# Cross-attention by pairs of heads, with a first pass for the maxima and the scores formed already turned

### What does this kernel compute?

```python
kv = concatenate([ctx_4096, norm(x)])              # 4352 rows of 1024
q = rms_norm(norm(x) @ Wq, q_norm_w)               # 32 heads of 128, 256 rows
k = rms_norm(kv @ Wk, k_norm_w)                    # 8 key heads of 128
v = kv @ Wv                                        # 4 query heads share one key head
scores = einsum('bhgqd,bhkd->bhgqk', q, k) / sqrt(128)
out = einsum('bhgqk,bhkd->bhgqd', softmax(scores), v)
x = x + out @ Wo
```

### Which lines change?

Two query heads of one key head (512 rows in all) are handled together, in 16 pairs of 17 steps; the loop is written out. For each pair a first pass forms high-by-high scores with the query rows on the partitions (17 units of two 512-column products), and VectorE reduces them to a maximum per row. The negated maxima are spread over partitions by a product with a diagonal matrix, which gives `shift`. The scores are then formed turned (keys on the partitions, 512 query rows as columns): `shift` is added by a product over 32 partitions with a matrix of 1/32, then come the three passes. ScalarE applies the exponential to the same two banks three times: to the high part, to a copy of 768 columns for GpSimd, and in place in PSUM. VectorE makes the low part and adds up 256 columns; GpSimd adds up 768 columns. The sums over partitions are formed by a product with ones, and VectorE inverts them in eight pieces. The low keys have one buffer, the high keys two, and the products with the values have 512 columns. The first four heads of the projection come after the last step.

```diff
+    PAIRS = HEADS // 2
     STEPS = KEY_TILES // 2
-    UNITS = 2 * CHUNKS
+    TOTAL = PAIRS * STEPS
+    UNITS = 17
+    WIDE = 2 * ROWS
+    PIECES = 8
+    POOLED = WIDE + ROWS
+    def units_at(G):
+        if G < 4:
+            return [n for n in (UNITS + 2 * G, UNITS + 2 * G + 1) if n < TOTAL]
+        return [G + 21] if G + 21 < TOTAL else []
+    def s_bank(G):
+        return 2 * (G % 2)
+    def o_bank(g):
+        return 4 + g % 2
         @block.tensor
+            def unit(n):
...
+                wait(eng, s_mx, n if n >= UNITS else n - 3)
+                bank = unit_bank(n)
...
+                    for half in range(2):
+                        at = (2 * cp + half) * BANK
+                        mm = eng.matmul(ps[:, bank + half, :], queries[:, g % 3, 0, qt * P:(qt + 1) * P],
+                                        keys_hi[j % 2][:, at:at + BANK], start=True, stop=True)
+            def scores(G):
...
+                wait(eng, s_acc, G - 1)
+                for i in range(2):
+                    eng.matmul(ps[:, s_bank(G) + i, :], share_r[32 * i:32 * (i + 1), :],
+                               shift[32 * i:32 * (i + 1), g % 2, :], start=True, stop=False)
+                for i in range(2):
+                    at = slice((2 * s + i) * P, (2 * s + i + 1) * P)
+                    for keys, part in ((keys_hi[j % 2], 0), (keys_hi[j % 2], 1), (keys_lo, 0)):
+                        mm = eng.matmul(ps[:, s_bank(G) + i, :], keys[:, at], queries[:, g % 3, part, :],
+                                        start=False, stop=(keys is keys_lo))
+                mm.then_inc(s_s, 1)
+            def weigh(G):
...
+                eng.wait_ge(s_acc, G + 1)
+                for i in range(2):
+                    for n, (v, part) in enumerate(PASSES):
+                        probs = (probs_hi[:, G % 3, :], probs_lo[:, G % 2, :])[part]
+                        mm = eng.matmul(ps[:, o_bank(g), :], value_parts[:, v, 2 * s + i, :],
+                                        probs[:, i * WIDE:(i + 1) * WIDE], ...)
+                mm.then_inc(s_pv, 1)
+            for n in range(UNITS):
+                unit(n)
+            spread(0)
+            for G in range(TOTAL):
+                g, s = G // STEPS, G % STEPS
+                scores(G)
+                for n in units_at(G):
+                    unit(n)
+                if s == SPREAD_AT and g + 1 < PAIRS:
+                    spread(g + 1)
+                if s == SUMS_AT and g > 0:
+                    spread_sums(g - 1)
+                if G > 1:
+                    weigh(G - 2)
+            weigh(TOTAL - 2)
+            weigh(TOTAL - 1)
+            eng.wait_ge(s_acc, TOTAL)
+            project(0, 0)
+            project(0, 1)
+            spread_sums(PAIRS - 1)
+            project(1, 0)
+            project(1, 1)
         @block.scalar
+            def exponentials(G):
+                rows = ps[:, s_bank(G):s_bank(G) + 2, :]
+                eng.wait_ge(s_s, G + 1)
+                wait(eng, s_pv, G - 2)
+                eng.activation(probs_hi[:, G % 3, :].rearrange("p (i n) -> p i n", n=WIDE), rows, ACT.Exp)
+                wait(eng, s_pacc, G - 2)
+                eng.activation(pooled[:, G % 3, :], rows.rearrange("p i n -> p (i n)")[:, 0:POOLED], ACT.Exp).then_inc(s_pp, 1)
+                eng.wait_ge(s_pp, G + 1)
+                eng.activation(rows, rows, ACT.Exp).then_inc(s_p, 1)
         @block.vector
+            def maximum(n):
...
+                    eng.tensor_reduce(part_max[:, g % 2, qt, cp:cp + 1],
+                                      ps[:, bank:bank + 2, :].rearrange("p b n -> p (b n)"), AX.X,
+                                      ALU.max).then_inc(s_mx, 1)
+            def low_probs(G):
+                eng.wait_ge(s_p, G + 1)
+                wait(eng, s_pv, G - 1)
+                eng.tensor_tensor(probs_lo[:, G % 2, :]..., ps[:, s_bank(G):s_bank(G) + 2, :],
+                                  probs_hi[:, G % 3, :]..., ALU.subtract)
+            def accumulate(G):
+                mine = acc[:, g % 2, POOLED:2 * WIDE]
+                rows = ps[:, s_bank(G) + 1, ROWS:WIDE]
...
+                    eng.wait_ge(s_acc, G)
+                    eng.tensor_tensor(mine, rows, mine, ALU.add).then_inc(s_acc, 1)
+            def invert(g, n):
...
+                eng.reciprocal(inverse[:, at], ps[:, o_bank(g), at]).then_inc(s_rc, 1)
+            for G in range(TOTAL):
+                for n in units_at(G):
+                    maximum(n)
+                low_probs(G)
+                accumulate(G)
+                if g > 0 and INVERT_AT <= s < INVERT_AT + PIECES:
+                    invert(g - 1, s - INVERT_AT)
         @block.gpsimd
+            def accumulate(G):
+                eng.wait_ge(s_pp, G + 1)
...
+                    eng.wait_ge(s_pacc, G)
+                    eng.tensor_tensor(mine, mine, pooled[:, G % 3, :], ALU.add).then_inc(s_pacc, 1)
```

More of the change, by code:

```diff
@@ L156, in banks @@
     def banks(self, t):
-        return slice(0, 2) if t == 0 else slice(2, 6, 3)
+        return slice(2 * t, 2 * t + 2)
     def product(self, eng, ps, par, t, g, start, stop):
         for n, (s, m) in enumerate(PASSES):
-            for half, bank in enumerate(((0, 1), (2, 5))[t]):
+            for half, bank in enumerate((2 * t, 2 * t + 1)):
                 mm = eng.matmul(ps[:, bank, :], self.outT[:, par, g, s, t * P:(t + 1) * P],
@@ L383, in _ @@
                 eng.wait_ge(s_vst[n], 16 * TILES)
[L384 to L387, removed]
+            shared.load_queries(eng, q_scratch, 0)
+            for n in range(2):
+                shared.load_keys(eng, k_scratch, 0, n)
+            shared.load_queries(eng, q_scratch, 1)
         @block.gpsimd
@@ L742, in cross_attention @@
+    minus_max = core.sbuf("minus_max", [P, 2, 4], stack=own)
+    s_q, s_hi, s_ost = shared.s_q, shared.s_hi, shared.s_ost
+    s_lo = [core.sem(f"x_keys_lo_loaded{n}") for n in range(3)]
+    s_val = [core.sem(f"x_values_loaded{n}") for n in range(3)]
+    s_ones = core.sem("x_ones")
+    s_unit = core.sem("x_max_products")
+    s_mx = core.sem("x_unit_max")
+    s_fm = core.sem("x_minus_max")
     s_diag = core.sem("x_diagonal")
     s_bc = core.sem("x_spread_product")
-    s_spread = core.sem("x_spread")
@@ L745, in cross_attention @@
[L745 to L770, removed]
@@ L783, in store @@
[L783 to L787, removed]
+    s_shift = core.sem("x_shift")
+    s_s = core.sem("x_scores")
+    s_pp = core.sem("x_probs_pooled")
+    s_p = core.sem("x_probs")
+    s_acc = core.sem("x_probs_lo_and_sums")
+    s_pacc = core.sem("x_summed_by_pool")
+    s_sum = core.sem("x_sums_folded_and_split")
@@ new lines, in cross_attention, with unit_bank, by_tile @@
+    s_pv = core.sem("x_pv")
+    s_ev = core.sem("x_o_evacuated")
+    s_sm = core.sem("x_sums_spread")
+    s_rc = core.sem("x_inverse_pieces")
+    s_out = core.sem("x_o_normed_and_split")
+    def s_bank(G):
+        return 2 * (G % 2)
+    def o_bank(g):
+        return 4 + g % 2
+    def unit_bank(n):
+        return 6 if n >= UNITS else (6, 0, 2, 4)[n % 4]
+    ones_wide = core.ones[:, :].unsqueeze(1).broadcast_to([P, WIDE // P, P])
+    def by_tile(ap):
+        return ap.rearrange("p (t n) -> p t n", n=P)
@@ L789, in cross_attention, with store @@
+    def store(eng, g):
+        eng.wait_ge(s_out, 3 * g + 3)
+        for n in range(2):
+            eng.dma_start(o_scratch[:, 2 * g:2 * g + 2, n, :],
+                          o_part[:, n, :].bitcast(F32).rearrange("p (h r) -> p h r", r=ROWS)).then_inc(s_ost, 16)
     with nc.Block() as block:
@@ new lines, in load_values @@
+            def load_values(j, n):
+                a, b = THIRDS[n]
+                wait(eng, s_pv, STEPS * (2 * j - 1) + b // 2)
+                eng.dma_start(value_parts[:, :, a:b, :].bitcast(F32), v_scratch[j, :, :, a:b, :]).then_inc(s_val[n], 16)
+            for n in range(3):
+                load_lo(0, n)
+                load_values(0, n)
+                if n == 0:
+                    shared.load_queries(eng, q_scratch, 2)
+            for n in range(2):
+                shared.load_keys(eng, k_scratch, 1, n)
@@ new lines, in _ @@
+            for g in range(PAIRS):
+                j = g // 2
+                more = g % 2 and j + 1 < KV_HEADS
+                for n in range(3):
+                    if n == 2 and g > 0:
+                        store(eng, g - 1)
+                    if more:
+                        load_lo(j + 1, n)
+                        load_values(j + 1, n)
+                    if g == PAIRS - 1 and n < 2:
+                        eng.wait_ge(s_s, STEPS * (PAIRS - 2))
+                        eng.wait_ge(s_unit, TOTAL)
+                        out.load_weights(eng, 0, n)
+                eng.wait_ge(s_s, STEPS * (g + 1))
+                if g + 3 < PAIRS:
+                    shared.load_queries(eng, q_scratch, g + 3)
+                if g % 2 and j + 2 < KV_HEADS:
+                    for n in range(2):
```

(192 more changed lines are left out.)

361 lines of the change are left out of this document (95 added, 266 removed).

### Where does the old version spend its time?

One profiled execution on the slowest core, in us unless ns is written; L12 is line 12 of the kernel. 1 busy time (PEld: TensorE's weight loads), 2 busy tenths in 40 slices (PEclk: granted clock), 3 DMA queues, 4 the chain that ended last, 5 costly groups with the idle time before them and its releaser, 6 DMA issues. The chain is left out here.

```text
span 2299.0 us, 35269 instructions
## 1 busy us (share of the span) xinstructions
PE 2183.8 (95%) x12710; PEld 1893.9 (82%) x12710; DVE 1207.0 (53%) x2404; ACT 1039.0 (45%) x2188; POOL 162.8 (7%) x136
## 2 busy tenths in 40 slices
PE   7999999999999996999999999999999999998789
PEld 6778888888888885899989989898898999876567
DVE  6832222222222221777767766676676777645654
ACT  5521111111111111566666666566666666732543
POOL 2500000000000000000000000000000000000100
PEclk9999999999999998999999999999999999999899
DMA  7834343434444344332240322214032230384242
GB/s 242 289 128 137 92 137 99 131 107 123 115 115 123 106 128 129 132 92 93 65 130 15 123 69 92 94 42 137 27 110 81 79 106 10 115 302 162 76 68 92
DMA packets 232946, 259.38 MB, mean 113 GB/s; under 512 B 26256, under 2 KB 180112, under 8 KB 232752
## 3 DMA queue, kind: packets, MB, share of 16 engines
q1 hardware_dynamic: 232752, 256.85, 35.8%
HBM read 167.69 MB, written 89.13 MB: 112 GB/s over the span
## 5 line engine op out<-in xcount | busy, mean ns | idle before, releaser
L1025 DVE TENSOR_TENSOR probsT_part<-psum,probsT_part 128x512 fp32r<-128x512 f32 x544 | 375.5, 690 | 326.3 <-ACT probsT_part L967 326.1
L877 PE MATMUL psum<-keysT_parts,queries 128*128 128x512 f32 (+1 forms) x1728 | 487.0, 407 | 21.9 <-PEq L303 21.9
L902 PE MATMUL psum<-probsT_part,values_parts 128*128 128x256 f32 x3264 | 494.3, 287 | 10.6 <-DVE probsT_part L1025 10.6
L902 PEld LDWEIGHTS psum<-probsT_part,values_parts 128*128 128x128 f32 x3264 | 455.1, 190 | 57.1 <-DVE probsT_part L1025 19.7
L967 ACT ACTIVATE probsT_part<-psum 128x512 fp32r<-128x512 f32 x544 | 324.3, 596 | 357.1 <-PE psum L889 357.1
L959 ACT ACTIVATE scores<-scores,minus_max 128x512 f32<-128x512 f32 (+1 forms) x576 | 398.5, 692 | 35.1 <-DVE minus_max L1019 35.1
L445 PE MATMUL psum<-wv_part,key_rowsT_part 128*128 128x512 f32 x1632 | 378.6, 391 | 2.7 <-DVE kT_out_parts L612 2.7
L445 PE MATMUL psum<-wk_part,key_rowsT_part 128*128 128x512 f32 x1632 | 379.1, 391 | 0.0
L1012 DVE TENSOR_SCALAR_CACHE_REDUCE scores<-psum 128x512 f32<-128x512 f32 (+1 forms) x576 | 364.3, 652 | 24.2 <-PE psum L877 24.1
L445 PEld LDWEIGHTS psum<-wv_part,key_rowsT_part 128*128 128x128 f32 x1632 | 308.3, 189 | 67.6 <-DVE kT_out_parts L612 3.2
L445 PEld LDWEIGHTS psum<-wk_part,key_rowsT_part 128*128 128x128 f32 x1632 | 303.8, 188 | 61.6
(11 more groups left out here) (153 smaller groups left out, 1503.8 us busy)
## 6 DMA issues: line engine op xcount, KB each, us to landing
v_scratch<-v_out_parts SPq DMA_DIRECT2D x68, 512.0 KB, 4.6
k_scratch<-kT_out_parts SPq DMA_DIRECT2D x68, 512.0 KB, 6.4
keysT_parts<-k_scratch SPq DMA_DIRECT2D x64, 512.0 KB, 4.5
values_parts<-v_scratch SPq DMA_DIRECT2D x32, 1024.0 KB, 5.5
v_out_parts<-in_WqB SPq DMA_DIRECT2D x32, 512.0 KB, 5.1
key_rows<-in_ctxT SPq DMA_DIRECT2D x32, 512.0 KB, 6.8
wo_raw<-in_Wo SPq DMA_DIRECT2D x16, 1024.0 KB, 7.0
q_scratch<-kT_out_parts SPq DMA_DIRECT2D x16, 512.0 KB, 6.9
```

The costliest lines, as they stand in the source:

```text
L877: mm = eng.matmul(ps[:, S_BANK + n % 3, 0:width], queries[:, m, s, (n % 2) * P:(n % 2 + 1) * P], keysT[k][:, at:at + width], start=(i == 0 ...
L902: mm = eng.matmul(ps[:, O_BANK + m % 2, 0:ROWS], values[s][:, 2 * p + k, :], probsT[v][:, (m + p) % 2, k, :], start=(p == 0 and k == 0 and ...
L1025: eng.tensor_tensor(probsT[1][:, (m + p) % 2, :, :], ps[:, T_BANK + (m + p) % 2, :].rearrange("p (k r) -> p k r", r=ROWS), probsT[0][:, (m ...
```

### How long did it take before?

| what | value |
|---|---|
| median of 3 runs | 2297.29 us (2295.28 to 2300.95) |
| profiled execution, own time | 2300.74 us |
| its span in the trace | 2299.0 us |
| granted TensorE clock, mean | 0.978 of full speed |
| PE busy | 2183.8 us (95%) |
| PEld (weight loads) busy | 1893.9 us (82%) |
| VectorE busy | 1207.0 us (53%) |
| ScalarE busy | 1039.0 us (45%) |
| GpSimd busy | 162.8 us (7%) |

### Did it help?

New time over old: 1.0036, so close to no change.

The changed kernel takes 2305.08 us (median of 9 runs, 2302.64 to 2309.71) against 2296.59 us for the kernel before (9 runs). The ratio is 1.0036, 95% interval 1.0022 to 1.0050: slower by a third of a per cent. The profiled execution took 2303.55 us, with a span of 2301.6 us.

A forecast was written before the change was run, and what follows sets the result against it. It took TensorE to bound the kernel before, and three limits within 10% to bound the new step: 272 x 3.6 = 979 against 1076 us, gain 97, 22 given back; 2297 - 97 + 22 = 2222 us, 2180 to 2285 eight times in ten.

The forecast's parts named there:

- TensorE bounds cross-attention.: Cross-attention before the change: bound by TensorE, about 3.96 us for the work of one new step, PE busy 389.4 of 400 us.
- Sixteen products at 0.217 us, 3.45 us a step.: TensorE in a new step: 16 products of 512 columns at 0.217 us each, about 3.45 us.
- less if the two 32-partition products overlap: Shift products of a step: if the two overlap, TensorE needs less than about 3.45 us a step; no size given.
- Three limits within 10% of each other, hence 3.6 us a step and not 3.45.: New step: three limits lie within 10% of each other, so 3.6 us expected where TensorE needs about 3.45.
- The durations of the other engines: Per step: VectorE 2.86 us plus inversions in half the steps, ScalarE 2.86 us, GpSimd about 1.8 us.
- the chain through the two pairs of score banks: Every second step: products 1.75, exponentials 2.86, VectorE 1.64, handing over some 0.6; 6.85 us, or 3.43 a step.
- The 0.6 us for handing over: In the chain through the score banks: some 0.6 us for handing over, out of 6.85 us.
- The fear that GpSimd and VectorE slow each other: In the steps: GpSimd and VectorE in each other's way, one possible cause of the chain stretching to 4.0 us a step.
- 3.6 us a step, 979 us for 272 steps.: All cross-attention steps: 272 x 3.6 = 979 us against 1076 before, a gain of 97 us.
- 12 us more before the steps, 10 us more after.: Given back: first maxima before any step, about 12 us; four heads' projection behind the last step, 48 products, about 10 us.
- The likeliest way to slower: Steps: the chain through two bank pairs stretches to 4.0 us a step, 2331 us in all; chance of ending slower 0.09.

### Why was the prediction wrong?

The prediction was 2222 us, 75 us faster; measured were 2305 against 2297 us. What decided it is the time of TensorE in a step (one step: two tiles of 128 keys for 512 query rows, 272 in all).

**The main cause.** The change was to relieve TensorE of the turning products; it gave TensorE as much other work, at a bad price. TensorE's time for two heads, worked out from the distances between starts in both traces:

| for two heads, us | before | after |
|---|---|---|
| scores, three passes | 25.8 | 23.2 |
| turning products | 12.1 | - |
| products with the values | 25.2 | 23.2 |
| products for the maxima | - | 7.7 |
| shift products, with the gaps around them | - | 11.0 |
| spreading products, waits, rest | 1.8 | 0.7 |
| together, and measured | 64.9 (twice 32.46) | 65.8 (65.79) |

So a pair of heads takes 0.9 us more than before. TensorE was busy for 400 of 400 us in the steady stretch, and the kernel's time followed its work: with the shift products over all 128 partitions instead of 32 it took 2251.3 us (0.981 of before), and without them 2136.9 (one run), where the changed kernel takes about 2303 on that chip. From the first step to the last product with the values the changed kernel is still 19 us shorter (1058.4 us against 1077.6), but only because the new code has no loop and projects the first four heads behind this stretch: the kernel before with its heads written out and nothing else changed took 2262.9 us (0.986 of before, 32 us less), and 1043.4 us for this stretch. Against that kernel the redesign costs 40 us: some 15 in the steps, 23 at the end (11 of them the projection that moved there), the rest before.

Point by point:

- *TensorE bounds cross-attention.* Right, and more so than said: it never waits in the steady stretch of the changed kernel.
- *Sixteen products at 0.217 us, 3.45 us a step.* The step that failed first. The price came from 138 products in 30 us of the input projections, and eight of these were turning products of 128 columns at about 0.1 us. A full product takes 0.228 us, so sixteen take 3.65: 0.20 us a step, 54 us in all.
- *"less if the two 32-partition products overlap".* The step that failed worst, since its sign was wrong. They do overlap (0.50 us for both), yet they cost 0.64 us a step where two products over 128 partitions cost 0.45. Taken over four times the rows, the same shift made the kernel 52 us faster. A second small pair right behind the first added only 0.26 us, so it is the switch that costs. The Trainium skill, page "TensorE: Matmul & The Clock Gate", section "Part 3: Packing small matmuls", says that small products in distinct row groups run at the same time, and that weight loads overlap running products only when the row groups differ. The trace agrees on the first. On the second it agrees beside the pair, where products over all rows and over 32 of them meet and the loads came late (0.35 and 0.24 us of idle time on the load side), but not for products over all 128 rows among themselves, whose loads follow each other within about 0.04 us under the running products. What the switch from 128 rows to 32 and back costs is a measurement of this case, about 0.4 us a step.
- *Three limits within 10% of each other, hence 3.6 us a step and not 3.45.* Only TensorE was a limit. The durations of the other engines were right (1.03, 1.2, 1.23 and 1.85 us), but the chain through the two pairs of score banks (products, exponentials, VectorE, then products again) took 3.24 us a step and not 3.43: 6.47 us for one use of the banks, with 1.2 us to spare. The 0.6 us for handing over was what was not there; the products of the chain took 2.1 us instead of 1.75. VectorE, inversions included, needed about 2.9 us a step (301 of 400 us). The fear that GpSimd and VectorE slow each other did not come true: the low part took 1225 ns beside a GpSimd that worked 60% of the time, as before. The Trainium skill, page "SBUF — State Buffer", section "Who interferes with whom", says that a VectorE instruction with at most one SBUF input, outside VectorE's 2-port modes, does not contend with GpSimd; the trace agrees: the large VectorE instructions of the steps read PSUM and at most one SBUF operand, and kept their durations.
- *3.6 us a step, 979 us for 272 steps.* Measured 3.83 us in a plain step, and 1058 us for all 272, 3.89 each. Of the error of 83 us in the total 79 are here: to the 3.45 us come 0.20 for the size of a product, 0.19 for the 32-partition pair and 0.04 for the three spreading products of a pair of heads, which I left out; the 0.15 that I had added for limits close together, which did not come, was not enough for them. The rest nearly cancels: the first four steps, with two units of maxima each and a lower clock (0.50 and 0.76 granted), took 10.9 us more than plain ones, and the last pair of heads, beside which no maxima are formed, about 8 us less.
- *12 us more before the steps, 10 us more after.* Together 22, measured 22.1, but by luck: -0.5 before and +22.6 after. The first maxima and their spreading lengthened the way from the first product to the first step by 7.5 us (23.4 against 15.9), where the forecast's own numbers, 17 reductions of 1.22 us against 13 us, give 8 and not 12; and the first product started 8 us sooner. At the end the loads of the first heads' outputs stood behind a store that became ready only at the end, TensorE idled for 5.2 us, and its next 24 products ran at 0.34 us instead of 0.23 (the granted clock was 0.74 from 1992.8 to 2006 us). Issuing these loads earlier took 7.9 us out of this stretch; the time came out about 5 us lower, with intervals that overlap (1.0014 of before against 1.0036).
- *The likeliest way to slower*, a chain through the banks stretched to 4.0 us a step, was not what happened. It was TensorE's own work.

### What carries over to other kernels?

Take the price of a product from the distance between the starts of two products of the same shape, not from a count over a stretch that holds other shapes. Small products that run side by side can cost more than full ones when a lone pair of them stands between full ones, as here: compare them with the plain form before shaping the data for them. Before a redesign is credited with a gain, measure what its side effects (here the loop written out) bring to the old code alone.

### What did the runs show of the hardware that was not expected?

- Two products over 32 partitions between products over 128 took 0.64 us of TensorE's time, two over 128 partitions 0.45 us; a second pair right behind the first added 0.26 us. The loss is in the switch, about 0.4 us for both directions together.
- Each turn of the hardware loop cost TensorE 3.2 to 5.0 us of standstill, and then a stretch at the lower clock level: four turning products took 1.11 us instead of 0.60, with a granted clock of 0.50 around the gap. The loop's five turns cost 34 us of the trace (22 of standstill, 12 behind it), and writing it out took 32 us off the time.
- Six products of 256 columns took 0.72 to 0.80 us, 0.12 to 0.13 a product, against 0.228 for 512 columns. Doubling the columns saved 8% of the time of the products with the values (25.2 to 23.2 us for two heads).
